# A scale of its own for the first piece of the x weights, and TensorE's transposes of the preceding tokens ahead of the Gram matrices

## The chip, the cores and the metric

The kernel runs on the 8 cores of one Trainium2 chip, each core on its own share of the tokens, with no exchange between them. The metric is the device time of the slowest core, in microseconds (us).

## What is computed

One layer on hidden states of 4 x 1024 x 256: a layer norm, and beside each other a state-space block (projection, causal convolution over 4 taps, SiLU, a scan over the tokens, gate, group norm, output projection) and a mixture of experts with a shared expert. Both are added to the input.

```python
x = L0_attn_hidden_states                 # (4, 1024, 256)
xn = _layernorm(x)
# state-space block: 32 heads of 64, 8 groups, 32 states
zxbcdt = (xn @ W_in + b_in) * mup_vector
z, xBC, dt = split(zxbcdt)
xBC = silu(conv(xBC, conv_w) + conv_b)    # 4 taps, causal
a = exp(softplus(dt + dt_bias) * -exp(A_log))
states = scan(a, dt * x * B);  y = states . C + D_param * x
y = group_rmsnorm(y * silu(z)) * norm_w
x = x + y @ W_out + b_out + ffn(xn)       # ffn: shared expert + top 2 of 8
```

## The kernel before

Each core computes 512 tokens of its own, and for the state that enters them it goes through the 512 tokens that precede them as well ("preceding" and "own" tokens, index 0 and 1). Tokens lie on the partitions at first: VectorE takes the mean and variance (`token_stats`), GpSimd the root (`token_roots`), VectorE normalises (`token_norm`), and TensorE turns them to features on partitions (`turn_tokens`). ScalarE takes an f16 high half (`tokens_high`), GpSimd the low half (`tokens_low`).

Weights in f32 are split into f16 high and low halves too, and each product is three matmuls (high by high, high by low, low by high; lines 570 to 572). Ahead of the split the weights are scaled by a power of two that comes from their largest column norm: TensorE makes the Gram matrix of the upper 16 bits of the weights (`gram`, line 620), VectorE takes its diagonal (`norms`, line 1371), TensorE spreads that over the partitions (`spread_diagonal`, line 631), VectorE takes the maximum (`scale`, line 1382) and clamps it, GpSimd raises it to -0.5 (`largest`, line 1220), and VectorE makes the factor and its reciprocal (lines 1389 to 1391). ScalarE then writes the high half (`split_high`, line 991 in one step, or lines 987 and 989 in two where GpSimd does the low half), and VectorE (`split_low`, line 1397) or GpSimd (line 1225) the low half. The reciprocal goes into the scale with which projections are taken out of PSUM (`ev_scale`, line 1527).

The x weights come in four pieces (`WX`, `CHUNKS`) of five blocks of 128 columns; block `k` stands at `place(k)`, and piece 0 holds blocks 16, 17, 0, 1 and 2. All four pieces have one scale. The low halves of pieces 0 and 1 are VectorE's (`LOW_X_ON_DVE`), those of 2 and 3 GpSimd's.

SyncE issues all transfers on one queue, in this order: preceding tokens, constants (identity among them), the four pieces of the x weights, parameters, rows (with A_log), own tokens, and further weights. VectorE waits for parameters and rows together (`s_par`, line 1523).

Each engine has its own queue and goes through it in order; the order of all engines behind the opening is written by hand in the list `MAIN`. The opening of the queues is:

- TensorE: Gram of pieces 0 and 1, transposes of the preceding tokens (two banks), Gram of pieces 2 and 3, the spread, and then `MAIN`: the first projections of the preceding tokens (`feed` 0), transposes of the own tokens, Gram of the gate weights, small products.
- VectorE: statistics and normalisation of the preceding tokens, norms, the wait at line 1523, the clamp of the rows (1524), `ev_bias` (1525), scale, `ev_scale`, tap constants (1529 to 1531), low half of piece 0, statistics of the own tokens, low half of piece 1, normalisation of the own tokens (1429), and then `MAIN`: the first convolution (1499, 1501).
- ScalarE: halves of the preceding tokens, the high halves of all pieces, then the results of `feed` 0 (1016).
- GpSimd: root for the preceding tokens, first half of `tokens_low`, root of the norm, second half of `tokens_low`, root for the own tokens (1230), low half of piece 2.

Of the kernel before, what the change touches and what calls it, by code (L numbers as in the profile page):

```python
# [9 lines left out]

# [1 line left out]

# [3 lines left out]
ALU = mybir.AluOpType  # L18
ACT = mybir.ActivationFunctionType
AX = mybir.AxisListType  # L20
F32 = mybir.dt.float32
# [5 lines left out]
P = 128  # L27
D = 256
KC = D // P
# [5 lines left out]
NX = DS // P  # L35
NB = G * S // P
NCONV = NX + 2 * NB
# [18 lines left out]
CB = 5  # L56
CHUNKS = NCONV // CB
# [17 lines left out]
GATES_AT = Q * G - 3  # L75

WX, WGU, WDOWN, WZ = range(4)
PIECES = {WX: CHUNKS, WGU: 4, WDOWN: 4, WZ: 4}

GU_BLOCKS = NF // PIECES[WGU]  # L80
# [15 lines left out]
def place(k):  # L96

    return k - NX if NX <= k < NX + NB else k + NB if k < NX else k
# [101 lines left out]
def layer_program(nc, x, w_x, w_z, w_small, w_gu, w_out, w_down, par, rows, constf, constb, c_rows, out):  # L200
    ctx = ExitStack()
    with ctx:
        def sb(name, shape, dt):
            return ctx.enter_context(nc.sbuf_tensor(name, shape, dt))

        def sem(name):
            return ctx.enter_context(nc.semaphore(name))
# [22 lines left out]
        NIN = 2 * NX + 2 * NB  # L230
# [6 lines left out]
        mup, b_in, conv_w, conv_b, d_par, norm_w, b_out, carries = views  # L237
# [14 lines left out]
        ev_scale = sb("ev_scale", [P, NIN], F32)  # L252
        ev_bias = sb("ev_bias", [P, NIN], F32)
        carrier = sb("carrier", [P, 1], F32)
        one = sb("one", [P, 1], F32)
        gmax = sb("gmax", [P, len(PIECES)], F32)
        up_s = sb("up_s", [P, len(PIECES)], F32)
        down_s = sb("down_s", [P, len(PIECES)], F32)

        assert D * HIDDEN_UP * 1.02 < 65504  # L260
        in_scale = sb("in_scale", [P, 1], F32)
# [116 lines left out]
        raw = {WX: raw_x, WGU: raw_gu, WDOWN: raw_down, WZ: raw_z}  # L378
# [20 lines left out]
        acc_bank, a_bank, d_bank = bank[0:2], bank[2:5], bank[5:8]  # L399
# [12 lines left out]
        s_raw_x = [sem(f"s_raw_x{i}") for i in range(CHUNKS)]  # L412
        s_raw = {WGU: sem("s_raw_gu"), WDOWN: sem("s_raw_down"), WZ: sem("s_raw_z")}

        MAGS = [WX, WGU, WDOWN, WZ]
        s_gram_x = sem("s_gram_x")
        s_diag = Signal(sem("s_diag"), MAGS)
        s_spread_x = sem("s_spread_x")
        s_norm = Signal(sem("s_norm"), MAGS)
        s_gmax = Signal(sem("s_gmax"), MAGS)  # L420
        s_up = Signal(sem("s_up"), MAGS)
# [63 lines left out]
        s_out = sem("s_out")  # L485

        block = ctx.enter_context(nc.Block())

        def diag_of(j):
            return scan_diag if j == WZ else early_diag  # L490
# [61 lines left out]
        def _(pe):  # L552
            mm = nc.tensor.matmul
# [36 lines left out]
            def turn_tokens(i):  # L590

                pe.wait_ge(s_xn, i + 1)
                for c in range(KC):
                    b = a_slot(("xn", i, c))
                    for q in range(Q):
                        last = nc.tensor.transpose(b[:, span(q)], xld[i][:, q, c * P:(c + 1) * P], ident)
                    last.then_inc(a_full.sem, 1)
# [13 lines left out]
            def gram(j, b, pieces):  # L611


                for i in pieces:
                    heads = raw[j][i].bitcast(BF16).rearrange("p (n two) -> p n two", two=2)[:, :, 1]
                    width = heads.shape[1]
                    for k in range(0, width, P):
                        w = heads[:, k:min(k + P, width)]
                        m = w.shape[1]
                        last = mm(b[0:m, 0:m], w, w, start=i == 0 and k == 0, stop=i == PIECES[j] - 1 and k + P >= width,  # L620
                                  skip_group_check=True)
                return last

# [4 lines left out]
            def spread_diagonal(j, b):  # L628

                pe.wait_ge(s_diag.sem, s_diag.at(j))  # L630
                return mm(b, one[:, 0:1].broadcast_to([P, P]), diag_of(j), start=True, stop=True)
# [210 lines left out]
                    pe.wait_ge(s_xl.sem, s_xl.at((i, c)))  # L842

            pe.wait_ge(s_first, 16)
            for i in range(CHUNKS):
                pe.wait_ge(s_raw_x[i], 16)
                last = gram(WX, acc_bank[0], [i])
                if i == 1:
                    turn_tokens(0)
            last.then_inc(s_gram_x, 1)  # L850
            pe.wait_ge(s_zero, 1)
            spread_diagonal(WX, acc_bank[1][:, 0:P]).then_inc(s_spread_x, 1)
            pairs_ready(0)
            for what, p in MAIN:
                if what == "feed":
# [121 lines left out]
        def _(act):  # L977
# [3 lines left out]

            def split_high(j, i, for_gpsimd=True):

                up, piece = up_s[:, j:j + 1], raw[j][i]
                if for_gpsimd:
                    scaled[j] += 1
                    fn(piece, piece, ACT.Copy, scale=up).then_inc(s_scaled[j], 1)
                    act.wait_ge(s_scaled[j], scaled[j])
                    fn(high_of[j][i], piece, ACT.Copy).then_inc(s_hi[j], 1)
                else:  # L990
                    fn(high_of[j][i], piece, ACT.Copy, scale=up).then_inc(s_hi[j], 1)

            def scale_known(j):
                act.wait_ge(s_up.sem, s_up.at(j))

            def tokens_high(i):

                act.wait_ge(a_full.sem, a_full.at(("xn", i, KC - 1)))
                for c in range(KC):
                    b = a_bank[a_full.pos[("xn", i, c)] % RA]  # L1000
                    fn(xh[i][:, c, :], b[:, :], ACT.Copy).then_inc(s_xh.sem, 1)
                    fn(x32[i][:, c, :], b[:, :], ACT.Copy).then_inc(a_done.sem, 1)
# [18 lines left out]


            tokens_high(0)
            scale_known(WX)
            for i in range(CHUNKS):
                split_high(WX, i, i >= LOW_X_ON_DVE)

            def prev_silu(i):
# [177 lines left out]
        def _(pool):  # L1206
# [9 lines left out]
            def largest(j):  # L1216

                pool.wait_ge(s_norm.sem, s_norm.at(j))
                g = gmax[:, j:j + 1]
                gp.tensor_tensor(g, g, half[:, 0:1], ALU.pow).then_inc(s_gmax.sem, 1)  # L1220
# [11 lines left out]
            def tokens_low(i, parts=range(KC)):  # L1232
                for c in parts:
                    pool.wait_ge(s_xh.sem, s_xh.at((i, c)))
                    pool.wait_ge(a_done.sem, a_done.at(("xn", i, c)))
                    gp.tensor_tensor(xl[i][:, c, :], x32[i][:, c, :], xh[i][:, c, :], ALU.subtract).then_inc(s_xl.sem, 1)

            token_roots(0)
            tokens_low(0, range(1))
            largest(WX)  # L1240
            tokens_low(0, range(1, KC))
            token_roots(1)
            for i in range(LOW_X_ON_DVE, CHUNKS - 1):
                split_low(WX, i, s_lo_x[i])
# [105 lines left out]
        def _(dve):  # L1350
# [3 lines left out]
            def link(ins):  # L1354

                links[0] += 1
                ins.then_inc(s_chain, 1)
                dve.wait_ge(s_chain, links[0])
# [7 lines left out]

            def norms(j):

                if j == WX:
                    dve.wait_ge(s_gram_x, 1)  # L1370
                    v.tensor_tensor(diag_of(j), acc_bank[0][:, 0:P], ident, ALU.mult).then_inc(s_diag.sem, 1)
                else:
                    v.tensor_tensor(diag_of(j), taken(("gram", j))[:, 0:P], ident, ALU.mult).then_inc(s_diag.sem, 1)
                    dve.wait_ge(s_diag.sem, s_diag.at(j))
                    v.memset(carrier[:, :], 0.0).then_inc(d_done.sem, 1)

            def scale(j):

                g = gmax[:, j:j + 1]
                if j == WX:  # L1380
                    dve.wait_ge(s_spread_x, 1)
                    link(v.tensor_reduce(g, acc_bank[1][:, 0:P], AX.X, ALU.max))
                else:
                    v.tensor_reduce(g, taken(("spread", j))[:, 0:P], AX.X, ALU.max).then_inc(d_done.sem, 1)
                    dve.wait_ge(d_done.sem, d_done.at(("spread", j)))
                v.tensor_scalar(g, g, 1e-36, 1e36, ALU.max, ALU.min).then_inc(s_norm.sem, 1)
                dve.wait_ge(s_gmax.sem, s_gmax.at(j))
                up, down = up_s[:, j:j + 1], down_s[:, j:j + 1]
                link(v.tensor_scalar(up.bitcast(U32), gmax[:, j:j + 1].bitcast(U32), 0x7F800000, None, ALU.bitwise_and))
                link(v.tensor_scalar(up, up, UP, None, ALU.mult))  # L1390
                v.reciprocal(down, up).then_inc(s_up.sem, 1)
                dve.wait_ge(s_up.sem, s_up.at(j))

            def split_low(j, i, done):

                dve.wait_ge(s_hi[j], i + 1)
                v.scalar_tensor_tensor(low_of[j][i], raw[j][i], up_s[:, j:j + 1], high_of[j][i],  # L1397
                                       ALU.mult, ALU.subtract).then_inc(done, 1)


# [118 lines left out]

            token_stats(0)  # L1520
            token_norm(0)
            norms(WX)
            dve.wait_ge(s_par, 2 * 16)
            v.tensor_scalar(row[:, 3, :], row[:, 3, :], A_LOG_TOP, None, ALU.min).then_inc(s_alog, 1)
            link(v.tensor_tensor(ev_bias[:, :], mup, b_in, ALU.mult))
            scale(WX)
            link(v.tensor_scalar(ev_scale[:, NX:NIN], mup[:, NX:NIN], down_s[:, WX:WX + 1], None, ALU.mult))
            last_tap = conv_w.rearrange("p (n t) -> p n t", t=TAPS)[:, :, TAPS - 1]
            v.tensor_tensor(tap_scale, ev_scale[:, NX:NIN], last_tap, ALU.mult)
            link(v.tensor_tensor(tap_bias, ev_bias[:, NX:NIN], last_tap, ALU.mult))  # L1530
            v.tensor_tensor(tap_bias, tap_bias, conv_b, ALU.add).then_inc(s_tap, 1)
            split_low(WX, 0, s_lo_x[0])
            token_stats(1)
            for i in range(1, LOW_X_ON_DVE):
                split_low(WX, i, s_lo_x[i])
# [325 lines left out]
```

## Time and profile before

| | us |
|---|---|
| median of 3 runs (lowest to highest) | 371.92 (371.02 to 372.02) |
| the profiled execution | 374.32 |
| its span on the slowest core (1) | 372.5 |
| spans of the eight cores | 365.7 to 372.5 |
| TensorE busy, share of the span | 321.5, 86% |
| VectorE busy | 272.6, 73% |
| ScalarE busy | 200.2, 54% |
| GpSimd busy | 124.6, 33% |

The profile is one execution, on the slowest core. Times in it count from the first instruction of the core. PE is TensorE, PEld its weight loads, DVE VectorE, ACT ScalarE, POOL GpSimd, SPq the queue of SyncE. A row of the timeline gives start, length, engine, source line, operation, output and inputs, the number of instructions put together, and in brackets the idle time ahead of it and what ended that.

### The profile page before, as it was taken

To read this page: it belongs to the slowest core of one execution; us is meant where nothing else is said; L and a number is where in the kernel's file an instruction comes from. 1 tells how busy PE (TensorE), PEld (TensorE's weight loads), DVE (VectorE), ACT (ScalarE), POOL (GpSimd) and SP (SyncE) were. 2 spreads that over 40 slices of the span, in tenths; PEclk is the share of its full clock that TensorE was granted. 3 is DMA by queue.
4 is the path that set the end of the run, shared out by engine and by line. 5 is a ranking of instruction groups with operands and counts; after the bars stand their busy time and mean duration, and the time that the engine had idled before them with its cause. 6 is when DMAs were issued, how large, how long until landed. Compare 5 with 4: busy or idle time off the path is not lost.

```text
span 372.5 us, 6608 instructions; the slowest of 8 cores (365.7 to 372.5 us)
## 1 busy us (share of the span) xinstructions
PE 321.5 (86%) x2565; PEld 209.0 (56%) x2565; DVE 272.6 (73%) x527; ACT 200.2 (54%) x363; POOL 124.6 (33%) x99
## 2 busy tenths in 40 slices
PE   0647959858499996999999799998999999997996
PEld 0517624424165653643444356886878877576985
DVE  2287389889788959979999945769899635983343
ACT  1292191383947793768785644445665567861000
POOL 1155304133532143084335233432445220445200
PEclk9966998998789999899999989998999999998999
DMA  7991520000000000001000055107110010000001
GB/s 191 327 332 71 166 75 0 0 1 2 0 3 0 2 2 1 2 1 57 2 0 0 0 139 202 31 3 255 30 30 15 19 29 0 2 0 0 2 0 56
DMA packets 7934, 19.05 MB, mean 51 GB/s; under 512 B 992, under 2 KB 5600, under 8 KB 7008
## 3 DMA queue, kind: packets, MB, share of 16 engines
q1 hardware_dynamic: 7904, 18.65, 15.8%
q8 instruction: 20, 0.33, 0.4%
q14 instruction: 10, 0.08, 0.1%
HBM read 17.59 MB, written 1.05 MB: 50 GB/s over the span
## 4 chain that ended last, share of the span: by engine, by line
PE 51%; DVE 21%; ACT 4%; issue 4%; POOL 2%; DVEq 0%; ACTq 0%; POOLq 0%
PE bank L958 7%; DVE arena L1501 6%; PE bank L570 6%; PE bank L572 6%; PE bank L571 6%; PE bank L826 5%; PE bank L820 4%; DVE xbc L1713 3%; PE bank L671 3%; PE bank L774 2%; PE bank L782 2%; PE bank L792 2%; DVE late L1501 2%; PE bank L783 2%; DVE hist L1514 1%
## 5 line engine op out<-in xcount | busy, mean ns | idle before, releaser
L1501 DVE SCALAR_TENSOR_TENSOR arena<-arena,parm 128x512 f32<-128x512 f32 x87 | 67.0, 816 | 3.1 <-ACT arena L1018 2.5
L1148 ACT ACTIVATE arena<-bank,da 128x128 f32<-128x128 f32 x128 | 36.5, 371 | 31.9 <-PE bank L783 25.1
L1016 ACT ACTIVATE arena<-bank,ev_bias,ev_scale 128x512 f32<-128x512 f32 x29 | 22.4, 780 | 31.7 <-PE bank L572 18.0
L1704 DVE SCALAR_TENSOR_TENSOR xbc<-xbc,parm,bank 128x128 f32<-128x128 f32 x64 | 19.3, 344 | 20.4 <-PE bank L826 20.1
L958 PE MATMUL bank<-gu_l,xbc 128*128 128x256 f32 x128 | 31.1, 405 | 0.0
L1261 POOL TENSOR_TENSOR arena<-arena 128x512 f16<-128x512 f32 (+1 forms) x9 | 15.3, 1696 | 39.7 <-ACT arena L1080 39.7
L1737 DVE SCALAR_TENSOR_TENSOR wd_l<-bank,gv,wd_l 128x256 f32<-128x256 f32 x32 | 13.9, 479 | 19.9 <-PE bank L958 17.8
L958 PEld LDWEIGHTS bank<-gu_l,xbc 128*128 128x128 f32 x128 | 25.8, 204 | 4.0
L570 PE MATMUL bank<-xh,gu_h 128*128 128x512 f16 (+1 forms) x68 | 26.4, 389 | 1.6 <-DVE arena L1601 1.2
L571 PE MATMUL bank<-xl,gu_h 128*128 128x512 f16 (+1 forms) x68 | 26.4, 388 | 0.0
L572 PE MATMUL bank<-xh,gu_l 128*128 128x512 f16 (+1 forms) x68 | 26.4, 388 | 0.0
L820 PE MATMUL bank<-arena 128*128 128x128 f32 x128 | 21.4, 291 | 1.8 <-DVE arena L1612 1.8
L570 PE MATMUL bank<-late,wx_h 128*128 128x512 f16 (+1 forms) x40 | 16.0, 406 | 7.7 <-DVE wx_l L1397 4.9
L1601 DVE SCALAR_TENSOR_TENSOR arena<-bank,in_scale,arena 128x512 f32<-128x512 f32 (+1 forms) x17 | 12.6, 744 | 13.1 <-issue 5.6
L1693 DVE TENSOR_TENSOR arena<-arena,bank 128x512 f32<-128x512 f32 x32 | 21.7, 681 | 0.6 <-PE bank L774 0.6
L1309 POOL TENSOR_TENSOR arena<-arena 128x512 f32<-128x512 f32 x8 | 11.1, 1386 | 31.6 <-ACT arena L1136 31.6
L826 PE MATMUL bank<-arena 128*64 128x128 f32 x256 | 21.5, 290 | 0.0
L1501 DVE SCALAR_TENSOR_TENSOR late<-late,parm 128x512 f32<-128x512 f32 x27 | 20.0, 741 | 0.0
L820 PEld LDWEIGHTS bank<-arena 128*128 128x128 f32 x128 | 17.9, 196 | 3.7 <-DVE arena L1612 2.2
L1270 POOL TENSOR_TENSOR arena<-sc,cf 128x1024 f32<-128x1024 f32 x8 | 15.2, 1902 | 13.9 <-PE bank L826 13.9
L620 PE MATMUL bank<-xbc 128*128 128x128 bf16 (+1 forms) x110 | 10.5, 256 | 10.6 <-DMA xbc<-w_x 10.5
L1261 POOL TENSOR_TENSOR late<-arena,late 128x512 f16<-128x512 f32 x8 | 12.1, 1522 | 21.8 <-ACT late L1080 21.8
(253 smaller groups left out, 824.3 us busy)
## 6 DMA issues: line engine op xcount, KB each, us to landing
xbc<-w_x SPq DMA_DIRECT2D x4, 640.0 KB, 10.6
xbc<-w_down SPq DMA_DIRECT2D x1, 2176.0 KB, 10.5
arena<-c_rows SPq DMA_DIRECT2D x32, 64.0 KB, 2.1
gu_h<-w_z SPq DMA_DIRECT2D x1, 2048.0 KB, 9.1
gu_l<-w_out SPq DMA_DIRECT2D x1, 2048.0 KB, 8.9
xbc<-w_gu SPq DMA_DIRECT2D x1, 1152.0 KB, 22.1
arena<-x SPq DMA_DIRECT2D x2, 512.0 KB, 9.0
xbc<-w_gu SPq DMA_DIRECT2D x1, 1024.0 KB, 15.1
```

Of the source, the lines that this page charges most:

```text
L570: mm(o, wh, rh, start=start, stop=False)
L571: mm(o, wh, rl, start=False, stop=False)
L572: return mm(o, wl, rh, start=False, stop=stop)
L820: mm(b[:, span(pr)], sbd[:, g, pr * P:(pr + 1) * P], crep[:, g, :], start=pr == 0, stop=False, skip_group_check=True)
L826: last = mm(b[HP * e:HP * (e + 1), span(pr)], xd[:, (4 * g + h) * HP:(4 * g + h + 1) * HP], mb[s % 2][:, span(h)], start=False, stop=True, ...
L958: last = mm(b[:, j * D:(j + 1) * D], xbc[:, n, span(2 * k + j)], wo[:, n, :], start=n == 2 * g, stop=n == 2 * g + 1)
L1016: ins = fn(u[n % RU][:, TAPS - 1:UW], b[:, :], ACT.Identity, bias=ev_bias[:, j:j + 1], scale=ev_scale[:, j:j + 1])
L1148: ins = fn(lb[s % 2][:, span(h)], b[:, span(h)], ACT.Exp, bias=da_own[:, q, 4 * g + h:4 * g + h + 1])
L1261: gp.tensor_tensor(hl[f % DOWN_LAG][0:m, :], hin[f % 2][0:m, :], hh[f % DOWN_LAG][0:m, :], ALU.subtract).then_inc(s_hl.sem, 1)
L1501: ins = v.scalar_tensor_tensor(a, uu[:, j:j + TT], w, a, ALU.mult, ALU.add)
L1693: v.tensor_tensor(mb[s % 2].rearrange("p (h i) -> p h i", h=4), lb[s % 2].rearrange("p (h i) -> p h i", h=4), acc_bank[g // 4][:, span(k)] ...
L1704: ins = v.scalar_tensor_tensor(xx, xx, d_par[:, 2 * g + k:2 * g + k + 1], b[:, span(k)], ALU.mult, ALU.add)
```

## The change

The first piece of the x weights gets a scale of its own (index `WX0`), and the other three share one (`WX`). TensorE transposes the preceding tokens first; then come Gram and spread of piece 0, then Gram and spread of pieces 1 to 3. ScalarE writes the high half of piece 0 behind the first scale and the others behind the second. GpSimd's root for the first scale stands between the two halves of `tokens_low`, and that for the second behind both. VectorE does norms and scale of piece 0, the output scales of its blocks (`mine`, two runs of columns), its low half, then norms and scale of the rest, the output scales of the other blocks (two runs), and the tap constants. No transfer is moved.

```diff
 WX, WGU, WDOWN, WZ = range(4)
+WX0 = 4
+N_SCALES = 5
...
+        def up_of(j, i):
+            k = WX0 if j == WX and i == 0 else j
+            return up_s[:, k:k + 1]
...
                 for i in pieces:
+                    if j == WX:
+                        pe.wait_ge(s_raw_x[i], 16)
...
-                        last = mm(b[0:m, 0:m], w, w, start=i == 0 and k == 0, stop=i == PIECES[j] - 1 and k + P >= width,
+                        last = mm(b[0:m, 0:m], w, w, start=i == pieces[0] and k == 0, stop=i == pieces[-1] and k + P >= width,
...
             pe.wait_ge(s_first, 16)
-            for i in range(CHUNKS):
-                pe.wait_ge(s_raw_x[i], 16)
-                last = gram(WX, acc_bank[0], [i])
-                if i == 1:
-                    turn_tokens(0)
-            last.then_inc(s_gram_x, 1)
+            turn_tokens(0)
             pe.wait_ge(s_zero, 1)
-            spread_diagonal(WX, acc_bank[1][:, 0:P]).then_inc(s_spread_x, 1)
+            for j, pieces in ((WX0, [0]), (WX, list(range(1, CHUNKS)))):
+                gram(WX, acc_bank[0], pieces).then_inc(s_gram_x.sem, 1)
+                spread_diagonal(j, acc_bank[1][:, 0:P]).then_inc(s_spread_x.sem, 1)
             pairs_ready(0)
...
             tokens_high(0)
+            scale_known(WX0)
+            split_high(WX, 0, False)
             scale_known(WX)
-            for i in range(CHUNKS):
+            for i in range(1, CHUNKS):
                 split_high(WX, i, i >= LOW_X_ON_DVE)
...
             tokens_low(0, range(1))
+            largest(WX0)
+            tokens_low(0, range(1, KC))
             largest(WX)
-            tokens_low(0, range(1, KC))
             token_roots(1)
...
             token_norm(0)
-            norms(WX)
+            norms(WX0)
             dve.wait_ge(s_par, 2 * 16)
             v.tensor_scalar(row[:, 3, :], row[:, 3, :], A_LOG_TOP, None, ALU.min).then_inc(s_alog, 1)
             link(v.tensor_tensor(ev_bias[:, :], mup, b_in, ALU.mult))
+            scale(WX0)
+            mine = [k for k in range(NCONV) if place(k) < CB]
+            others = [k for k in range(NCONV) if place(k) >= CB]
+
+            def output_scales(blocks, j):
+
+                for a, group in itertools.groupby(enumerate(blocks), lambda t: t[1] - t[0]):
+                    run = [NX + k for _, k in group]
+                    cols = slice(run[0], run[-1] + 1)
+                    link(v.tensor_scalar(ev_scale[:, cols], mup[:, cols], down_s[:, j:j + 1], None, ALU.mult))
+
+            output_scales(mine, WX0)
+            split_low(WX, 0, s_lo_x[0])
+            norms(WX)
             scale(WX)
-            link(v.tensor_scalar(ev_scale[:, NX:NIN], mup[:, NX:NIN], down_s[:, WX:WX + 1], None, ALU.mult))
+            output_scales(others, WX)
             last_tap = conv_w.rearrange("p (n t) -> p n t", t=TAPS)[:, :, TAPS - 1]
             v.tensor_tensor(tap_scale, ev_scale[:, NX:NIN], last_tap, ALU.mult)
             link(v.tensor_tensor(tap_bias, ev_bias[:, NX:NIN], last_tap, ALU.mult))
             v.tensor_tensor(tap_bias, tap_bias, conv_b, ALU.add).then_inc(s_tap, 1)
-            split_low(WX, 0, s_lo_x[0])
             token_stats(1)
```

## Rows read from the trace of the kernel before

**Rows 1.** The cores, two of eight: span and mean granted TensorE clock.
```profile
core 1: 372.5 us, clock 0.941
...
core 3: 372.4 us, clock 0.941
```

**Rows 2.** Part 4 of the page: shares by engine of the chain that ended last.
```profile
PE 51%; DVE 21%; ACT 4%; issue 4%; POOL 2%; DVEq 0%; ACTq 0%; POOLq 0%
```

**Rows 3.** Timeline of core 1, TensorE's opening: start, length, engine, line, operation.
```profile
9.62 1.22 PE L620 MATMUL bank<-xbc 128*128 128x128 bf16 x10 [9.62 <-DMA xbc<-w_x]
...
12.78 1.91 PE L596 MATMUL bank<-cf,arena 128*128 128x128 f32 x8
...
14.48 2.10 PE L620 MATMUL bank<-xbc 128*128 128x128 bf16 x20
...
22.44 0.58 PE L570 MATMUL bank<-late,wx_h 128*128 128x512 f16 x1 [4.92 <-DVE wx_l L1397]
...
30.32 1.97 PE L596 MATMUL bank<-cf,arena 128*128 128x128 f32 x8 [3.40 <-DVE arena L1429]
```

**Rows 4.** Timeline, issue of the rows; transfers by line: KB, us to landing.
```profile
4.34 0.62 SPq L518 DMA_DIRECT2D row<-rows  x1
...
row<-rows SPq DMA_DIRECT2D x1, 64.0 KB, 12.3
```

**Rows 5.** Timeline of core 1, VectorE's opening.
```profile
8.73 1.38 DVE L1429 TENSOR_SCALAR arena<-arena,mv,rstd 128x256 f32<-128x256 f32 x4 [1.20 <-POOL rstd L1230]
...
16.62 0.29 DVE L1371 TENSOR_TENSOR late<-bank,cf 128x128 f32<-128x128 f32 x1 [6.51 <-PE bank L620]
16.83 0.32 DVE L1524 TENSOR_SCALAR row<-row 128x32 f32<-128x32 f32 x1
...
17.63 0.29 DVE L1382 TENSOR_REDUCE gmax<-bank 128x1 f32<-128x128 f32 x1 [0.38 <-PE bank L631]
...
19.15 0.16 DVE L1391 RECIPROCAL down_s<-up_s 128x1 f32<-128x1 f32 x1
19.35 0.54 DVE L1527 TENSOR_SCALAR ev_scale<-parm,down_s 128x20 f32<-128x20 f32 x1
19.92 0.20 DVE L1529 TENSOR_TENSOR late<-ev_scale,parm 128x20 f32<-128x20 f32 x1
...
20.25 0.18 DVE L1531 TENSOR_TENSOR late<-late,parm 128x20 f32<-128x20 f32 x1
20.75 1.55 DVE L1397 SCALAR_TENSOR_TENSOR wx_l<-xbc,up_s,wx_h 128x1280 f16<-128x1280 f32 x1 [0.31 <-ACT wx_h L991]
22.22 1.40 DVE L1417 BATCH_NORM_STATS2 stat<-arena 128x6 f32<-128x256 f32 x4
...
26.60 3.66 DVE L1429 TENSOR_SCALAR arena<-arena,mv,rstd 128x256 f32<-128x256 f32 x4 [0.91 <-POOL rstd L1230]
```

**Rows 6.** Timeline of core 1, ScalarE.
```profile
19.35 2.62 ACT L991 ACTIVATE wx_h<-xbc,up_s 128x1280 f16<-128x1280 f32 x2 [2.56 <-DVE down_s L1391]
...
26.99 1.43 ACT L1016 ACTIVATE arena<-bank,ev_bias,ev_scale 128x512 f32<-128x512 f32 x2
```

**Rows 7.** Timeline of core 1, GpSimd.
```profile
24.31 2.25 POOL L1230 TENSOR_TENSOR rstd<-veps,half 128x4 f32<-128x4 f32 x1 [4.46 <-DVE veps L1423]
26.54 2.60 POOL L1225 TENSOR_TENSOR wx_l<-xbc,wx_h 128x1280 f16<-128x1280 f32 x1
```

**Rows 8.** Timeline of core 1, the releases from 41 to 50 us.
```profile
41.54 0.19 DVE L1436 TENSOR_REDUCE lmax<-bank 128x4 f32<-128x32 f32 x1 [3.13 <-PE bank L607]
...
45.36 2.00 ACT L991 ACTIVATE gu_h<-xbc,up_s 128x2048 f16<-128x2048 f32 x1 [1.12 <-DVE down_s L1391]
...
47.48 2.35 DVE L1397 SCALAR_TENSOR_TENSOR gu_l<-xbc,up_s,gu_h 128x2048 f16<-128x2048 f32 x1 [1.84 <-ACT gu_h L991]
...
50.08 0.38 PE L570 MATMUL bank<-xh,gu_h 128*128 128x512 f16 x1 [0.45 <-DVE gu_l L1397]
```

**Rows 9.** Windows of core 1 (PEclk third from the end); core 0's timeline, two rows.
```profile
30.00:35.00 5.00, 4.68 (x36) 4.62 (x37) 5.00 (x11) 2.18 (x5) 1.45 (x1) 0.50 0.04 13
...
30.26 1.97 PE L596 MATMUL bank<-cf,arena 128*128 128x128 f32 x8 [3.23 <-DVE arena L1429]
...
40.06 0.19 DVE L1436 TENSOR_REDUCE lmax<-bank 128x4 f32<-128x32 f32 x1 [3.14 <-PE bank L607]
```

More of the change, by code:

```diff
@@ L13 @@
+import itertools
 from contextlib import ExitStack
@@ L255, in layer_program @@
         one = sb("one", [P, 1], F32)
-        gmax = sb("gmax", [P, len(PIECES)], F32)
-        up_s = sb("up_s", [P, len(PIECES)], F32)
-        down_s = sb("down_s", [P, len(PIECES)], F32)
+        gmax = sb("gmax", [P, N_SCALES], F32)
+        up_s = sb("up_s", [P, N_SCALES], F32)
+        down_s = sb("down_s", [P, N_SCALES], F32)
         assert D * HIDDEN_UP * 1.02 < 65504
@@ L413, in layer_program @@
         s_raw = {WGU: sem("s_raw_gu"), WDOWN: sem("s_raw_down"), WZ: sem("s_raw_z")}
-        MAGS = [WX, WGU, WDOWN, WZ]
-        s_gram_x = sem("s_gram_x")
+        MAGS = [WX0, WX, WGU, WDOWN, WZ]
+        s_gram_x = Signal(sem("s_gram_x"), [WX0, WX])
         s_diag = Signal(sem("s_diag"), MAGS)
-        s_spread_x = sem("s_spread_x")
+        s_spread_x = Signal(sem("s_spread_x"), [WX0, WX])
         s_norm = Signal(sem("s_norm"), MAGS)
@@ L982, in split_high @@
             def split_high(j, i, for_gpsimd=True):
-                up, piece = up_s[:, j:j + 1], raw[j][i]
+                up, piece = up_of(j, i), raw[j][i]
                 if for_gpsimd:
@@ L1367, in norms @@
             def norms(j):
-                if j == WX:
-                    dve.wait_ge(s_gram_x, 1)
+                if j in (WX0, WX):
+                    dve.wait_ge(s_gram_x.sem, s_gram_x.at(j))
                     v.tensor_tensor(diag_of(j), acc_bank[0][:, 0:P], ident, ALU.mult).then_inc(s_diag.sem, 1)
@@ L1379, in scale @@
                 g = gmax[:, j:j + 1]
-                if j == WX:
-                    dve.wait_ge(s_spread_x, 1)
+                if j in (WX0, WX):
+                    dve.wait_ge(s_spread_x.sem, s_spread_x.at(j))
                     link(v.tensor_reduce(g, acc_bank[1][:, 0:P], AX.X, ALU.max))
@@ L1396, in split_low @@
                 dve.wait_ge(s_hi[j], i + 1)
-                v.scalar_tensor_tensor(low_of[j][i], raw[j][i], up_s[:, j:j + 1], high_of[j][i],
+                v.scalar_tensor_tensor(low_of[j][i], raw[j][i], up_of(j, i), high_of[j][i],
                                        ALU.mult, ALU.subtract).then_inc(done, 1)
```

## The prediction

> **What bounds the kernel now.** I read four views, in this order. The cores first: core 1 is the slowest, core 3 a tenth of a microsecond behind [rows 1], so the time is theirs and I work on core 1. Then the chain that ended last: its shares add up to 82% of the span [rows 2], so it is followed back only to about 66 us, and the opening, which the change edits, is not on it. That doesn't make the opening free; it has to be followed, in the timeline.
>
> The timeline gives this chain. VectorE computes the diagonal of the Gram matrix at 16.62, the scale of all x weights is known at 19.31 (end of the reciprocal), the low half of piece 0 is split from 20.75, the statistics of the core's own tokens begin at 22.22 and their normalisation ends at 30.26 [rows 5]. TensorE starts the transposes of these tokens at 30.32, and its idle time is put down to that normalisation, line 1429 [rows 3]. From there each step is released by the one before: transposes, the Gram matrix of the gate weights and the small products run back to back on TensorE, VectorE waits for the small products until 41.54, ScalarE waits for the scale of the gate weights until 45.36, VectorE for ScalarE's high half until 47.48, TensorE for the low half until 50.08 [rows 8]. So what counts for this change is when the normalisation of the own tokens ends. The first projection of the preceding tokens, at 22.44 [rows 3], looks like the goal of the opening, but its result is first read by the convolution that stands behind that normalisation on VectorE.
>
> **The change part by part.** Times below are those of core 1, and a shift of its span of 372.5 is taken to be a shift of the profiled execution (374.32, that is 1.8 us around the span). That execution is 2.4 us above the median of 371.92; I add the shift to the median.
>
> *TensorE's opening.* The transposes need the normalised tokens, which are ready at 10.11 [rows 5], instead of coming behind two Gram pieces at 12.78. Eight take 1.91 us, ten Gram matmuls 1.22 us [rows 3]: transposes to about 12.05, Gram of piece 0 to about 13.3. All that is added there is one more spread of a diagonal. The rest of the Gram matrix moves behind that spread, and has until the second call of the scale, about 21.9 (below), to end: hidden by some 4 us.
>
> *The wait that takes over.* The scale of piece 0 could then be known some 3.3 us earlier. But on VectorE the wait for the two parameter transfers, line 1523, stands between the norms of piece 0 and its scale. The row transfer is issued at 4.34 and lands 12.3 us later, at 16.64 [rows 4]. Before, that wait cost nothing, since the norms themselves only came at 16.62. Now VectorE idles in it from about 13.6, with everything of its queue behind it. From the clamp of the row (16.83) to the reduction (17.63) took 0.80, of which 0.38 was a wait for TensorE [rows 5] that is now gone: 0.42. So the reduction starts at about 16.7 + 0.42 + 0.05 = 17.2 instead of 17.63: a gain of 0.45, not 3.3. A core on which the row lands sooner gains up to about 0.9, and zero is the other end, if the row lands with the same spread on the other side. On this queue the transfer's place is unchanged, so I take 0.45. The scale of piece 0 is known at 18.86.
>
> The Trainium skill ("DMA: Bandwidth & Descriptors", section "Queues, rings and completion order") says that completion is not in order of issue for one issuing engine. By that the small row transfer might land ahead of the weight pieces, and the time would be that of the third rival below; this trace shows the row at 16.64, after all that was issued before it.
>
> *Piece 0's split.* Unchanged in itself: ScalarE's high half starts at 19.35, VectorE's low half 1.40 later, and that takes 1.55 [rows 5, 6]. It now ends at 18.86 + 0.04 + 1.40 + 1.55 = 21.85. The output scales of piece 0's blocks, two small operations, lie under ScalarE's 1.40. GpSimd's largest value moves ahead of its second token half, which then runs beside these two; even at 0.54 for one so held [rows 5], they fit.
>
> *The second scale, on VectorE's only queue.* Behind that split come the norms and the scale of pieces 1 to 3: diagonal, TensorE's spread, reduction, clamp, GpSimd's root, three small operations. The same sequence ran from 16.62 to 19.31, 2.69 us, nearly all of it waiting on other engines [rows 5]. Nothing hides it: behind it in VectorE's queue stand the output scales, the taps, the statistics and normalisation of the own tokens; behind TensorE's spread stands the first projection; behind ScalarE's wait stand the halves of pieces 1 to 3. So the second scale is known at 21.88 + 2.69 = 24.57. TensorE's spread may be slower after its pause; 0.3 more is the upper bound.
>
> *The scaled constants.* Before, they ran from 19.35 to 20.43 and VectorE then waited 0.31 for ScalarE all the same [rows 5]: they were covered by the high half of piece 0. Now that cover is gone, since the next thing in the queue, the statistics, needs no ScalarE. Two operations of about 0.22 with their link (0.18 for one such in the same stretch without GpSimd beside it, 0.54 with it) and the three of the taps, 19.92 to 20.43, give 0.45 + 0.51 + 0.07 = about 1.05; bounds 0.9 and 1.7. The statistics start at about 25.6 instead of 22.22.
>
> *From the statistics on.* The distance to the end of the normalisation was 30.26 - 22.22 = 8.04 [rows 5], and I keep it. The low half of piece 1 in it needs ScalarE's high half: 24.6 + 1.3 = 25.9, in time for 27.5. GpSimd's root of the variances takes 2.25 beside that split, as before [rows 7]. So the normalisation ends at about 33.65.
>
> *The sum.* Minus 0.45 (scale of piece 0), plus 2.69 and 0.03 (norms and scale of the rest), plus 1.05 (constants uncovered), plus 0.08 (statistics that overlapped the end of the split): +3.4 us on core 1, +3.0 on a core with the sooner row, +3.3 for the slowest. Bounds from the parts: +2.85 (row sooner, constants at 0.9) and +4.8 (no gain, constants at 1.7, a slow spread).
>
> *What comes late elsewhere.* ScalarE's last high half ended at 26.99 after a start at 19.35, with 1.3 for each of the first two pieces [rows 6]; now 24.6 + 6.4 = 31.0, and the two convolution inputs end about 32.5, before the normalisation at 33.65: hidden, by 1.1 us. The first projection starts at about 22.8, 0.4 later: hidden likewise. GpSimd's low halves and the transfer of the down weights that waits for the last of them move with the own tokens, by the same 3.3. Nothing behind 30.32 has an absolute time to wait for; every release in [rows 8] is by an engine. So the shift is not taken up and reaches the end: 371.92 + 3.3 = **375.2 us**.
>
> **The rivals.** *One, not slower: VectorE's idle time takes it up.* VectorE waited 3.13 us for the small products [rows 8], and its convolution before that is no one's bound. If the own tokens' normalisation were early for TensorE, only the 0.45 gained would be left: 371.5. It decides at one point, whether TensorE's idle time before the transposes of the own tokens is released by line 1429. It is, after 3.40 us [rows 3], and the Gram matrix and small products stand behind it in TensorE's order. Chance 0.05.
>
> *Two: the normalisation gets its short form.* Its four operations took 3.66 beside GpSimd's low half of piece 2 (2.60 from 26.54), and 1.38 for the preceding tokens with GpSimd idle [rows 5, 7]. If GpSimd's split came after them, 2.28 would be saved: 375.2 - 2.3 = 372.9. For that ScalarE's high half of piece 2 must be later than the root. It is due at 24.6 + 1.3 + 2.6 = 28.5, the root ends at 25.6 + 4.34 = 29.95 (26.56 - 22.22 in [rows 5]): 1.45 us too early for this. Chance 0.05.
>
> The Trainium skill ("GPSIMD Engine Reference", section "Key points") says that GpSimd shares its interfaces to SBUF with VectorE, and names VectorE instructions in a two-port mode or with two inputs as those that contend. By that this rival's saving is open to whatever parts the two, and the trace's 3.66 against 1.38 agrees.
>
> *Three: the parameters land early.* If the wait at line 1523 were over by 13.6, the reduction would come 1.05 after piece 0's Gram (as 17.63 after the end of the last Gram matmuls at 14.48 + 2.10 [rows 3, 5]), at 14.35, 3.3 earlier; the added 3.86 (the sum without its gain) stays: +0.6, or 372.5. Against it: the landing at 16.64, and no transfer is moved. Chance 0.03.
>
> *Four: TensorE's clock.* From 30 to 35 us core 1 was granted 0.50, that is the 1.2 GHz level, after a pause before the own tokens' transposes [rows 9]. Core 0 started them at 30.26 and its VectorE got the small products at 40.06, core 1 from 30.32 at 41.54 [rows 9, 3, 8]: 1.42 us that differ by when the clock rose. The pause now grows from 3.4 to some 5 us, so I expect the same loss; if the slowest core is luckier, +1.9, or 373.8. Chance 0.12. The other way costs nothing on the slowest core, which already pays the long form.
>
> That the change doesn't do what it says is in part the forecast itself: the scale of piece 0 comes hardly earlier.
>
> **How the numbers follow.** Forecast 0.70, its own range 374.8 to 376.7; rival four 0.12; one 0.05; two 0.05; three 0.03; a remainder of 0.05, 0.03 of it faster and 0.02 above all. The range takes in forecast and rival four with their bounds: from 371.92 + 2.85 - 1.4 = 373.4 to 376.7. About 0.3%, 1.1 us, is what a measurement of this kernel can tell from no change: rivals one, two and three lie within it (0.13), faster has 0.03, slower 0.84.
>
> **What would show it.** In the profile after: VectorE idle until the clamp of the parameter row, at 16.6 to 16.7; the first scale known near 18.9, the second near 24.6; the statistics of the own tokens near 25.6; TensorE's transposes of the own tokens near 33.7; the small products taken near 44.9. Wrong if the statistics of the own tokens start before 24, if their normalisation is shorter than 3 us, or if TensorE waits for something else before those transposes.

## The result and the profile after

The changed kernel takes 375.15 us (median, 374.37 to 375.49), the kernel before in the same comparison 371.97 (371.02 to 372.37). The ratio is 1.0086, with a 95% interval of 1.006 to 1.0112: slower by 3.2 us, where 3.3 was forecast. In some executions of most kernels here a part of the cores is granted less of the clock (0.92 to 0.93 where the rest have 0.94 to 0.96) and the time is some 2% longer, or more; these are left out of the times and ratios, and the stages that are read from traces end before such cores stand out.

The profiled execution after is 374.87, its span 373.1 on core 1. That of before was 374.32, so the two profiled spans differ by only 0.6; the mean span of the eight cores went from 369.0 to 371.9 (+2.9), close to the shift of the medians.

The cores after, those of [rows 1]:

```profile
core 1: 373.1 us, clock 0.939
...
core 3: 372.3 us, clock 0.934
```

Head and parts 1 and 4 of the page after: busy time, and the chain that ended last [rows 2].

```profile
span 373.1 us, 6623 instructions; the slowest of 8 cores (370.8 to 373.1 us)
...
PE 321.1 (86%) x2567; PEld 207.6 (56%) x2567; DVE 274.4 (74%) x536; ACT 200.1 (54%) x363; POOL 125.6 (34%) x100
...
PE 50%; DVE 21%; ACT 4%; issue 4%; POOL 2%; DVEq 0%; ACTq 0%; POOLq 0%
```

No engine is busier by more than 2 us and the chain has nearly the same shares. What changed is when things start. The timeline of core 1 after, TensorE and VectorE, answers to [rows 3] and [rows 5]:

```profile
7.64 1.38 DVE L1438 TENSOR_SCALAR arena<-arena,mv,rstd 128x256 f32<-128x256 f32 x4 [1.21 <-POOL rstd L1238]
...
9.17 1.94 PE L603 MATMUL bank<-cf,arena 128*128 128x128 f32 x8 [9.17 <-DVE arena L1438]
...
12.21 0.29 DVE L1380 TENSOR_TENSOR late<-bank,cf 128x128 f32<-128x128 f32 x1 [3.19 <-PE bank L629]
...
16.54 0.18 DVE L1533 TENSOR_SCALAR row<-row 128x32 f32<-128x32 f32 x1 [4.03 <-DMA row<-rows]
...
16.86 0.29 DVE L1391 TENSOR_REDUCE gmax<-bank 128x1 f32<-128x128 f32 x1
...
18.38 0.17 DVE L1400 RECIPROCAL down_s<-up_s 128x1 f32<-128x1 f32 x1
...
18.58 0.79 DVE L1544 TENSOR_SCALAR ev_scale<-parm,down_s 128x3 f32<-128x3 f32 x2
20.04 1.55 DVE L1406 SCALAR_TENSOR_TENSOR wx_l<-xbc,up_s,wx_h 128x1280 f16<-128x1280 f32 x1 [0.67 <-ACT wx_h L997]
21.51 0.28 DVE L1380 TENSOR_TENSOR late<-bank,cf 128x128 f32<-128x128 f32 x1
21.85 0.79 PE L640 MATMUL bank<-late,one 128*128 128x128 f32 x2 [5.42 <-DVE late L1380]
22.43 0.63 PE L577 MATMUL bank<-late,wx_h 128*128 128x512 f16 x1
...
24.20 0.16 DVE L1400 RECIPROCAL down_s<-up_s 128x1 f32<-128x1 f32 x1
...
25.36 1.40 DVE L1426 BATCH_NORM_STATS2 stat<-arena 128x6 f32<-128x256 f32 x4
...
29.75 3.66 DVE L1438 TENSOR_SCALAR arena<-arena,mv,rstd 128x256 f32<-128x256 f32 x4 [0.92 <-POOL rstd L1238]
...
33.47 1.97 PE L603 MATMUL bank<-cf,arena 128*128 128x128 f32 x8 [5.78 <-DVE arena L1438]
...
43.93 0.19 DVE L1445 TENSOR_REDUCE lmax<-bank 128x4 f32<-128x32 f32 x1 [3.14 <-PE bank L614]
```

The row at 16.54 is the point of the case. The norms of piece 0 are done at 12.50, and VectorE then waits 4.03 us for the rows' transfer, which lands when it did before. The first scale is known at 18.55, 0.76 sooner than the one scale of before. Then a second scale comes, from 21.51 to 24.36, and the own tokens' statistics start at 25.36 instead of 22.22. The transposes of these tokens start at 33.47, 3.15 later than in [rows 3]. The first projection, at 22.43, is where it was.

### The profile page after: what moved, and what is told of

Read it like the earlier page. It is cut to its first block, busy times and chain, and to the rows that moved or that the text cites. A ratio compares the mean times of both kernels' runs of the same rounds, so it can differ in the third digit from the quotient of the medians.

```text
span 373.1 us, 6623 instructions; the slowest of 8 cores (370.8 to 373.1 us)
## 1 busy us (share of the span) xinstructions
PE 321.1 (86%) x2567; PEld 207.6 (56%) x2567; DVE 274.4 (74%) x536; ACT 200.1 (54%) x363; POOL 125.6 (34%) x100
## 3 DMA queue, kind: packets, MB, share of 16 engines
HBM read 17.59 MB, written 1.05 MB: 50 GB/s over the span
## 4 chain that ended last, share of the span: by engine, by line
PE 50%; DVE 21%; ACT 4%; issue 4%; POOL 2%; DVEq 0%; ACTq 0%; POOLq 0%
PE bank L964 7%; DVE arena L1510 6%; PE bank L577 6%; PE bank L579 6%; PE bank L578 6%; PE bank L835 5%; PE bank L829 4%; DVE xbc L1735 3%; PE bank L680 3%; PE bank L783 2%; PE bank L791 2%; PE bank L801 2%; DVE late L1510 2%; PE bank L792 2%; DVE hist L1523 1%
## 5 line engine op out<-in xcount | busy, mean ns | idle before, releaser
L1510 DVE SCALAR_TENSOR_TENSOR arena<-arena,parm 128x512 f32<-128x512 f32 x87 | 70.8, 860 | 2.9 <-ACT arena L1024 2.6
L964 PE MATMUL bank<-gu_l,xbc 128*128 128x256 f32 x128 | 30.2, 397 | 0.0
L577 PE MATMUL bank<-xh,gu_h 128*128 128x512 f16 (+1 forms) x68 | 27.4, 404 | 1.4 <-DVE arena L1623 1.4
L578 PE MATMUL bank<-xl,gu_h 128*128 128x512 f16 (+1 forms) x68 | 27.4, 403 | 0.0
L579 PE MATMUL bank<-xh,gu_l 128*128 128x512 f16 (+1 forms) x68 | 27.4, 403 | 0.0
L792 PE MATMUL bank<-cumb,cb 96*128 96x128 bf16 x128 | 18.3, 221 | 0.0
L791 PE MATMUL bank<-cb 128*128 128x128 bf16 x128 | 18.3, 221 | 0.0
```

The source lines that it names most:

```text
L577: mm(o, wh, rh, start=start, stop=False)
L578: mm(o, wh, rl, start=False, stop=False)
L579: return mm(o, wl, rh, start=False, stop=stop)
L791: mm(b[:, span(h)], identb, maskneg, start=True, stop=False, skip_group_check=True)
L792: last = mm(b[:, span(h)], sel[H][:, 4 * g + h:4 * g + h + 1].broadcast_to([96, P]), cumb[:, span(q)], start=False, stop=True, skip_group_ ...
L964: last = mm(b[:, j * D:(j + 1) * D], xbc[:, n, span(2 * k + j)], wo[:, n, :], start=n == 2 * g, stop=n == 2 * g + 1)
```

## The experiments

The ratios of the first four runs below stand against the kernel before on the same chip. The others, but for the last, have too few times for a ratio, so these are read from their traces. This table gives the start of three stages in us, each the mean of the eight cores of one profiled execution: TensorE's transposes of the own tokens, VectorE taking the small products, TensorE's first expert matmul.

| kernel | own transposes | small products | first expert |
|---|---|---|---|
| before | 30.43 | 40.72 | 49.26 |
| after | 33.44 | 44.12 | 52.65 |
| par_later | 30.60 | 41.14 | 49.67 |
| turn_first | 30.58 | 40.80 | 49.37 |
| delay_ahead | 33.42 | 44.35 | 52.90 |
| delay_behind | 30.84 | 43.29 | 51.84 |
| after_pool_waits | 30.98 | 43.01 | 51.55 |
| before_pool_waits, two runs | 28.26, 28.22 | 40.34, 40.22 | 48.89, 48.76 |
| reorder | 27.80 | 42.93 | 51.46 |
| reorder_par | 25.34 | 40.38 | 48.91 |
| before_pool_conv | 28.02 | 39.35 | 49.16 |
| after_pool_conv | 31.29 | 41.58 | 52.60 |
| pool_late | 28.09 | 38.26 | 46.90 |

**Does the parameter wait hold the first scale?** The changed kernel with that wait moved:

```diff
-            dve.wait_ge(s_par, 2 * 16)
-            v.tensor_scalar(row[:, 3, :], ...)
-            link(v.tensor_tensor(ev_bias[:, :], mup, b_in, ALU.mult))
             scale(WX0)
+            dve.wait_ge(s_par, 2 * 16)
+            v.tensor_scalar(row[:, 3, :], ...)
+            link(v.tensor_tensor(ev_bias[:, :], mup, b_in, ALU.mult))
```

> The changed kernel, with the wait for parameters and rows, the clamp of the rows and the bias behind the scale of piece 0 instead of ahead of it. If that wait holds the first scale back (my theory), the scale of piece 0 is known at about 16 instead of 18.5, TensorE's transposes of the own tokens start near 30.7 to 31.1 instead of 33.5, and the time falls by 2.4 to 2.8, to 372.4 to 372.8. If the wait only covers another one (the rival: the first scale is late for another reason), the scale of piece 0 stays near 18.5 and the time at 375.2.

The ratio to the kernel before is 1.0002 (0.9975 to 1.0028). VectorE's timeline of core 1 in this kernel:

```profile
11.99 0.29 DVE L1380 TENSOR_TENSOR late<-bank,cf 128x128 f32<-128x128 f32 x1 [3.19 <-PE bank L629]
...
14.69 0.16 DVE L1400 RECIPROCAL down_s<-up_s 128x1 f32<-128x1 f32 x1
16.13 0.18 DVE L1534 TENSOR_SCALAR row<-row 128x32 f32<-128x32 f32 x1 [1.28 <-DMA row<-rows]
...
16.98 1.55 DVE L1406 SCALAR_TENSOR_TENSOR wx_l<-xbc,up_s,wx_h 128x1280 f16<-128x1280 f32 x1
...
21.99 1.40 DVE L1426 BATCH_NORM_STATS2 stat<-arena 128x6 f32<-128x256 f32 x4
```

The first scale is known at 14.85, and the statistics start at 21.99, 0.23 before those of [rows 5]. So the wait cost some 3 us (2.84 at the transposes in the table, 3.1 by the two ratios), and without it the own scale of piece 0 gains as much as the second scale costs: no more is shown. The time expected, 372.4 to 372.8, is a ratio of 1.0012 to 1.0022, above the measured one but within its interval. The first scale came at 14.85 and not at 16; VectorE then waits for the rows once more, 1.28 us, so not all of that is gained.

**Does the order of TensorE's opening count by itself?** In the kernel before:

```diff
+            turn_tokens(0)
             for i in range(CHUNKS):
                 pe.wait_ge(s_raw_x[i], 16)
                 last = gram(WX, acc_bank[0], [i])
-                if i == 1:
-                    turn_tokens(0)
```

> The kernel before, with the transposes of the preceding tokens ahead of all Gram matmuls and nothing else changed. My theory: the one scale still waits for the last piece's Gram at about 16.6, so nothing behind it moves and the time is that of before within 0.3% (371 to 373). Rival: the order of TensorE's opening is itself worth something, by the clock or by an earlier token half: 1 us or more either way.

The ratio is 0.9991 (0.9964 to 1.0017): no difference that can be told. The transposes of the preceding tokens start 3.3 earlier (9.42 instead of 12.75, mean of the cores), those of the own tokens where they did.

**Is a delay on VectorE taken up by its idle time (rival one)?** In the kernel before, once ahead of `token_stats(1)` and once behind `token_norm(1)`:

```diff
+            for _ in range(17):
+                link(v.tensor_scalar(carrier[:, :], carrier[:, :], 1.0, None, ALU.mult))
```

> The kernel before, with 17 linked operations on one column (0.19 us each by the distance of the linked operations of the scale, 3.2 in all) on VectorE ahead of the statistics of the own tokens. They compute nothing that is used. My theory: all that follows moves by 3.2 and the time is 375.2. Rival one (VectorE's idle time while it waits for the small products takes it up): 372.0.

> The same 17 operations in the kernel before, put behind the normalisation of the own tokens, ahead of the first convolution. My theory: VectorE has 2.7 and 3.1 us of idle time before the small products come, so the time stays at 372.0 within 0.3%. Rival (VectorE's queue is the bound throughout the opening, whatever stands in it): 375.2, as with the delay ahead.

Ahead of the statistics the 17 operations took 3.17 us, the transposes of the own tokens moved by 3.0, and the ratio is 1.0091 (1.0055 to 1.0128), 3.4 us. Rival one falls there. But the second expectation of mine falls too: behind the normalisation the ratio is 1.005 (1.0027 to 1.0073), 1.9 us and not 0. VectorE's timeline of core 3 in that run, and GpSimd's:

```profile
29.66 3.16 DVE L1538 TENSOR_SCALAR carrier<-carrier 128x1 f32<-128x1 f32 x17
...
33.00 2.76 DVE L1499 TENSOR_SCALAR arena<-arena,parm 128x512 f32<-128x512 f32 x2
...
35.69 6.42 DVE L1501 SCALAR_TENSOR_TENSOR arena<-arena,parm 128x512 f32<-128x512 f32 x6
...
33.03 2.46 POOL L1236 TENSOR_TENSOR xl<-arena,xh 128x512 f16<-128x512 f32 x2 [4.41 <-ACT arena L1002]
...
35.44 2.80 POOL L1225 TENSOR_TENSOR wx_l<-xbc,wx_h 128x1280 f16<-128x1280 f32 x1
```

The delayed convolution now meets GpSimd's low halves, and its eight operations take 9.1 us (33.00 to 42.11). In the kernel before they took 5.0, and GpSimd's two token halves took the longer time, 3.88. Core 1 before:

```profile
30.32 0.99 DVE L1499 TENSOR_SCALAR arena<-arena,parm 128x512 f32<-128x512 f32 x2
31.24 4.05 DVE L1501 SCALAR_TENSOR_TENSOR arena<-arena,parm 128x512 f32<-128x512 f32 x6
33.55 3.88 POOL L1236 TENSOR_TENSOR xl<-arena,xh 128x512 f16<-128x512 f32 x2 [4.41 <-ACT arena L1002]
...
37.98 0.29 DVE L1373 TENSOR_TENSOR late<-bank,cf 128x128 f32<-128x128 f32 x1 [2.70 <-PE bank L620]
```

It looks as if the one under way is let through first. Idle time was there, 2.70 here and 3.13 in [rows 8], so 5.8 us on core 1 (4.4 on core 0), but 3.2 of delay and 4.1 of collision are more.

**Does GpSimd's low half hold the normalisation (rival two)?** GpSimd waits ahead of its low half of piece 2, in both kernels:

```diff
+            pool.wait_ge(s_xn, 2)
             for i in range(LOW_X_ON_DVE, CHUNKS - 1):
                 split_low(WX, i, s_lo_x[i])
```

> The changed kernel; GpSimd waits for the normalisation of the own tokens ahead of its low half of piece 2. Theory: the four operations of the normalisation take 1.4 instead of 3.66, TensorE's transposes of the own tokens start 2.3 earlier, near 31.1, and the time falls by 2.3 to 372.9, 0.25% above the kernel before. Rival: GpSimd's low half only moves on to hold the first convolution instead, the small products are taken no earlier, and the time stays at 375.2.

> The same wait in the kernel before. Theory: transposes of the own tokens near 28.1 instead of 30.4, time 369.7, 0.6% below the kernel before, which would then be the fastest so far without any scale of its own. Rival: the first convolution is held instead, as GpSimd held it in the run with the delay behind the normalisation, and half or more of the 2.3 is lost: 371 to 372.

> The kernel before, GpSimd's low half of piece 2 waiting for the normalisation only, timed against the kernel before on an undisturbed chip. By the trace of its first run the small products come 0.4 earlier than before, since GpSimd then holds the convolution: ratio 0.999, against 0.994 if the earlier transposes of the own tokens counted by themselves.

The normalisation takes 1.38 in all three, and the transposes start 2.2 to 2.5 earlier. But the small products are taken only 1.1 earlier (after) and 0.4 and 0.5 (before): the rival is right, the collision has moved to the convolution. VectorE on core 3 of before_pool_waits:

```profile
26.77 1.38 DVE L1430 TENSOR_SCALAR arena<-arena,mv,rstd 128x256 f32<-128x256 f32 x4 [0.91 <-POOL rstd L1230]
...
28.62 2.26 DVE L1515 COPY hist<-arena 128x3 f32<-128x3 f32 x1 [0.39 <-ACT arena L1016]
30.79 2.78 DVE L1500 TENSOR_SCALAR arena<-arena,parm 128x512 f32<-128x512 f32 x2
33.49 6.42 DVE L1502 SCALAR_TENSOR_TENSOR arena<-arena,parm 128x512 f32<-128x512 f32 x6
```

A copy of three columns takes 2.26 here, where two took 0.22 before. The second run of before_pool_waits repeats the trace of the first; its times leave open whether the ratio is 0.999 or 0.994.

**Can the second scale's waits be filled?** In the changed kernel, and with the parameter wait moved as well:

```diff
             norms(WX)
+            token_stats(1)
             scale(WX)
...
-            token_stats(1)
+            token_norm(1)
             for i in range(1, LOW_X_ON_DVE):
                 split_low(WX, i, s_lo_x[i])
-            token_norm(1)
```

> The changed kernel; VectorE takes the statistics of the own tokens between norms and scale of pieces 1 to 3, and their normalisation ahead of the low half of piece 1. Theory: the waits of the second scale are filled, and the normalisation finds GpSimd idle: transposes of the own tokens near 28 to 28.5, 5 earlier than in the changed kernel. ScalarE's last high half then ends near 32 and the first convolution starts only at 33, so the gain against the kernel before is at most 1: 371. If GpSimd holds this convolution as with the delay behind the normalisation, 2 to 3 more: 374. Rival (the end follows the transposes of the own tokens alone): 369.7.

> As the one before, and the wait for parameters and rows behind the scale of piece 0. Theory: everything some 2.8 earlier: transposes of the own tokens near 25.5, first convolution at 31. If that is not held, the small products are taken near 37.5 and the time is 368.5 to 369; if GpSimd holds it by 4, near 40.5 and 371.9. Rival (the end follows the transposes of the own tokens alone): 367.

The transposes of the own tokens come at 27.80 and 25.34, 5.6 and 8.1 before those of the changed kernel. The small products gain 1.2 and 3.7 on it. The convolution waits for ScalarE's last high halves and then meets GpSimd, as in the expectations' worse branch. On core 3 the six tap operations take 8.23 us in both runs, against 4.06 in the changed kernel. On one chip after_pool_waits took 374.5 to 374.7 (two executions), reorder 373.3 to 373.6 (three), reorder_par 371.0 to 371.1 (two) and before_pool_waits 371.1 (one). By these few, the changed kernel with all this only draws level with a kernel of one scale, and the end doesn't follow the own tokens' transposes alone.

**Is the rest a matter of where GpSimd's low halves stand?** In both kernels GpSimd waits for the first convolution instead:

```diff
+            pool.wait_ge(s_pconv, 2)
             for i in range(LOW_X_ON_DVE, CHUNKS - 1):
```

> The kernel before; GpSimd waits for the first convolution of VectorE (and with it for the normalisation of the own tokens) ahead of its low half of piece 2. Theory: VectorE's normalisation and convolution both find GpSimd idle; the transposes of the own tokens start near 28.2, the convolution ends near 33.4, and the small products, now set by TensorE, are taken near 38, 2.7 earlier than in the kernel before; the ratio to the kernel before is 0.993. GpSimd's three late low halves end near 41, ahead of its next root at 42. Rival (what GpSimd does late holds something behind): ratio 0.998 or more.

> The same wait in the changed kernel. Theory: transposes of the own tokens near 31.0, small products taken near 41.3, so 2.8 earlier than in the changed kernel and still some 3 later than in the kernel before with this wait: ratio to the kernel before 1.001 to 1.002. Rival (the changed kernel's loss is itself a collision with GpSimd, which this wait removes): both kernels with this wait take the same time, 0.993.

In before_pool_conv the small products are taken as expected where TensorE was granted 1.00 throughout (38.1 on core 3); core 2, granted 0.50 from 32 to 36 us, has them at 41.5, and the mean is 39.35. The first expert matmul doesn't move: on the four cores that have them early (0, 3, 4 and 7) GpSimd's last low half now holds one of the small operations behind them, for 2.85 instead of 0.43 on core 3 of before_pool_conv:

```profile
38.91 2.61 POOL L1225 TENSOR_TENSOR wx_l<-xbc,wx_h 128x1280 f16<-128x1280 f32 x1
38.95 2.85 DVE L1448 TENSOR_TENSOR late<-late,row 128x256 f32<-128x256 f32 x1
```

The rival holds here. The changed kernel keeps its distance: 52.60 against 49.16 at the first expert matmul, 3.4, as without the wait. It has it already at the transposes, 3.3, and there GpSimd holds neither kernel: the normalisation takes 1.38 and the convolution 1.00 and 4.06 on every core of both runs. So its loss is not a collision with GpSimd. Times don't add to this: one of after_pool_conv counts, 373.56 us, beside 371.78 to 374.59 for the kernel before on that chip, and none of before_pool_conv. The last run moves that low half as well, in the kernel before:

```diff
                     tokens_low(p)
-                    split_low(WX, CHUNKS - 1, s_lo_x[CHUNKS - 1])
                 if what == "scale":
                     largest(p)
+                    if p == WGU:
+                        split_low(WX, CHUNKS - 1, s_lo_x[CHUNKS - 1])
```

> The kernel before; GpSimd waits for the first convolution ahead of its low half of piece 2, and its low half of piece 3 comes behind the root for the gate weights. Theory: nothing of GpSimd is left beside VectorE's normalisation, first convolution and small products; transposes of the own tokens near 28.2, small products taken near 38.1, ScalarE's high half of the gate weights near 42.0 and the first expert matmul near 46.7, each 2.5 earlier than in the kernel before; time 369.4, ratio 0.993. Rival (a low half of GpSimd takes its 2.6 us from VectorE wherever it stands): first expert matmul near 49.2 as in the run without the second move, ratio 1.

VectorE on core 3 of this kernel:

```profile
25.63 1.39 DVE L1431 TENSOR_SCALAR arena<-arena,mv,rstd 128x256 f32<-128x256 f32 x4 [0.91 <-POOL rstd L1230]
...
27.56 1.00 DVE L1501 TENSOR_SCALAR arena<-arena,parm 128x512 f32<-128x512 f32 x2
28.47 4.06 DVE L1503 SCALAR_TENSOR_TENSOR arena<-arena,parm 128x512 f32<-128x512 f32 x6
...
37.45 0.19 DVE L1438 TENSOR_REDUCE lmax<-bank 128x4 f32<-128x32 f32 x1 [3.14 <-PE bank L607]
```

None of these is held any more: the normalisation, the convolution and the small operations have their short forms, and the first expert matmul comes at 46.90, 2.4 before that of the kernel before. The ratio to it is 0.9949, but its interval, 0.9892 to 1.0005, just takes in 1. That this version beats the kernel before is shown for the stages, one execution of each, and likely, not certain, for the time. The changed kernel is not the way to it.

## Why the prediction was right, and where its steps were not

The mechanism is the one forecast, and the runs bear out its two halves: the parameter wait eats the early scale (par_later gives some 3 us back), and a delay ahead of the own tokens' statistics reaches the end in full (delay_ahead). The sum on core 1 was +3.4 and is +3.15 at the transposes. By its terms:

- *Scale of piece 0.* Forecast 0.45 earlier, measured 0.76 (19.31 to 18.55; 0.92 on the mean of the cores). The row's clamp began at 16.54 instead of 16.7, and from there to the reduction took 0.32 instead of 0.42 and a link: before, GpSimd's token half had stood beside the clamp (0.32 instead of 0.18). This is the term that was most mis-sized, and it carries the difference.
- *The second scale.* 2.69 forecast, 2.85 measured. TensorE's spread took 0.79 at a granted clock of 0.50, after 5.42 us of idle time, where it took 0.46 at 1.00 before. The bound of 0.3 more held, and the value taken, nothing, was too low.
- *Constants uncovered.* 1.05 forecast, 24.36 to 25.36, 1.00. Piece 0's own output scales, 0.79 beside GpSimd, were hidden under ScalarE with 0.67 to spare.
- *From the statistics on.* 8.04 forecast, 8.05 (25.36 to 33.41), GpSimd's hold on the normalisation included: 3.66 as before.
- *ScalarE and the first projection.* The convolution's inputs end at 32.20, 1.2 before the normalisation; 1.1 was forecast. The first projection was forecast 0.4 later and came where it was; both were hidden, as the prediction says.
- *The small products* on core 1 came at 43.93, not at 44.9. This step missed by 1 us: from the transposes to them took 10.46 against 11.22 in the kernel before. In the windows of core 1 TensorE was granted 0.80 there, against 0.74 before, the more luckily placed rise of rival four. On the mean of the cores it went the other way, 10.68 against 10.29.

The windows of core 1, after and then before (granted clock third from the end):

```profile
33.40:44.00 10.60, 10.53 (x108) 10.47 (x109) 5.46 (x14) 2.18 (x5) 6.45 (x3) 0.80 0.01 2
```

```profile
30.30:41.60 11.30, 11.29 (x108) 11.22 (x109) 5.40 (x13) 2.18 (x5) 6.46 (x3) 0.74 0.06 14
```

That 3.2 stands so close to 3.3 is in part luck. The sum was 3.4 for core 1, the 3.3 for the slowest core was a choice between it and 3.0, and the interval of the ratio is 2.2 to 4.2 us. The prediction also took the shift of core 1's span for that of the time, and this step the two profiles don't bear out: on core 1 the shift is 3.15 at the transposes, 2.38 at the first expert matmul (50.08 to 52.46) and 0.6 at the end. Before, core 1 was one of the two cores with the lowest granted clock in the opening (0.72 from 30 to 41 us, the same on core 3, 0.81 to 0.84 on the others). From the first expert matmul to the end it took 322.4 before and 320.6 after, and the eight cores of before range from 317.1 to 322.4; what made that difference is open.

*The rivals.* One is refuted where the change sits (delay_ahead). That VectorE's idle time would take up a delay behind the normalisation was my own belief, though, and it is wrong by 1.9 us (delay_behind). Two was priced at the whole 2.28; where GpSimd only waited for the normalisation (after_pool_waits), no more than 1.1 us was left at the small products, as the convolution was held in its place. Three's price is borne out as far as the interval goes: 0.6 slower forecast, 0.1 measured within 0.3% either way. That nothing behind 30.32 has an absolute time to wait for holds for lateness alone: once the own tokens come 2 us early, TensorE's Gram matrix of the gate weights waits for these weights to land (1.01 us on core 3 of before_pool_waits).

In the profile after, the clamp of the rows began between 16.16 and 17.04 on the eight cores, and was released by the rows' transfer on each. The Trainium skill ("DMA: Bandwidth & Descriptors", section "Queues, rings and completion order") says that completion is not in order of issue for one issuing engine; on core 1 the rows landed where they had, by 16.54 us against 16.64. The Trainium skill ("GPSIMD Engine Reference", section "Key points") names VectorE instructions with two inputs in SBUF, or in a two-port mode, as those that contend with GpSimd. The two-input taps of the convolution agree, 6.42 against 4.06.

## What to carry to other kernels

Before bringing a step forward, read what stands between it and its consumer in that engine's queue: here a wait for a transfer, free while another wait ended later, took over at once. A second pass of a short chain that crosses three engines costs its whole length on an in-order queue unless other work is put into its waits. And a gain at one stage has to be followed to the next one that is late; where two engines hold each other's way, look for that collision again one stage further on.

## What I had not expected of the hardware

A low half of GpSimd under way can hold a VectorE operation for nearly all that remains of it, however small that operation is: 2.26 us for a copy of three columns, 2.85 for one of 0.43. Not every operation is held. On core 3 of after_pool_conv GpSimd's last low half runs from 41.82 to 44.43, and VectorE has these rows:

```profile
42.45 0.41 DVE L1455 TENSOR_TENSOR late<-bank,row 128x256 f32<-128x256 f32 x1
42.90 1.81 DVE L1457 TENSOR_TENSOR late<-late,row 128x256 f32<-128x256 f32 x1
```

The first reads one input from PSUM (`bank`) and keeps its short form; the second has the same size, reads both from SBUF and is held to the end of the low half. The other way round, GpSimd's two token halves took 3.88 us when VectorE's taps were there first, and 2.27 with VectorE out of the way (core 3 of pool_late). Operations on one column were not held: the three of the scale at 18.00 to 18.55 in the profile after ran in 0.15 to 0.17 beside GpSimd's 1.15.
